# Router scores spread over the partitions by DMA instead of TensorE, in a tower with a top-k feed-forward

## The edit

The scores of batches 0 to 14 no longer go through TensorE. The sync engine's queue writes the 128x4 score tile to DRAM and reads the 512 values back to every partition of a new 128x512 tile; `count_higher` reads that tile in place of PSUM bank 4, with a stride of four elements, since the row comes back partition by partition. The last batch keeps the transposes. With bank 4 out of use there, TensorE's transposes of the embedding rows of the next batch are spread otherwise: tile 1 uses bank 5 in place of 0 and stands beside tile 0. On VectorE, `result` comes after all four score reductions, `split_v` likewise, both `rows_lo` come before `take_quad`, and some further operations of the step change places.

```diff
+        score_dram = nc.dram_tensor("score_row", [1, SEQ], F32, kind="Internal").ap()
+        score_rows = sb("score_rows", [P, SEQ])
...
-        ROWS_BANK, V_BANK = (7, 0, 7, 0), (2, 3, 5, 7)
+        ROWS_BANK, V_BANK = (7, 5, 7, 0), (2, 3, 5, 7)
...
+            def score_row(b):
+                after(sp, "score", b)
+                sp.dma_start(score_dram[0, :].rearrange("(p t) -> p t", t=TILES), score[:, :]).then_inc(s_row_out, 16)
+                after(sp, "rank", b - 1)
+                apart(sp, (s_row_out, (b + 1) * 16))
+                sp.dma_start(score_rows[:, :], score_dram[0, :].partition_broadcast(P)).then_inc(s_row_back, 16)
+
+            score_row(0)
             load_selected(0)
             store_base(0)
             with sp.Fori(1, BATCHES - 2) as b:
+                score_row(b)
                 load_selected(b)
                 store_base(b)
+            score_row(BATCHES - 2)
...
             def count_higher(b, ts):
-                after(ve, "srow_ps", b)
+                def by_tile(x):
+                    return x.rearrange("p (t x) -> p t x", x=P)
+
+                if isinstance(b, int) and b == BATCHES - 1:
+                    after(ve, "srow_ps", 0)
+                    row = ps[:, 4, :].rearrange("p (t x) -> p t x", x=P)
+                else:
+                    after_dma(ve, s_row_back, b, 16)
+                    row = score_rows[:, :].rearrange("p (x t) -> p t x", t=TILES)
...
             def step(b, last=False):    # VectorE
                 rope(b, 0)
-                split_v(b, (0,))
                 scores(b - 1, (0,))
-                if not last:
-                    result(b - 2)
                 scores(b - 1, (1,))
                 scores(b - 1, (2,))
                 scores(b - 1, (3,))
+                if not last:
+                    result(b - 2)
+                split_v(b, (0,))
                 split_v(b, (1,))
                 rope(b, 1)
                 split_v(b, (2,))
+                split_v(b, (3,))
                 count_higher(b - 1, (0,))
-                split_v(b, (3,))
                 count_higher(b - 1, (1,))
                 count_higher(b - 1, (2,))
                 take_lk(b)
                 count_higher(b - 1, (3,))
                 make_weight(b - 1)
                 make_slot(b - 1)
-                take_quad(b)
                 if more:
                     rows_lo(b + 1, 0)
+                    rows_lo(b + 1, 1)
+                take_quad(b)
+                split_kv(b)
                 mask_quad(b)
-                if more:
-                    rows_lo(b + 1, 1)
                 split_lq(b)
-                split_kv(b)
                 gate_out(b, 0)
-                if more:
-                    h_stats(b + 1, 0)
                 gate_out(b, 1)
-                split_gated(b, 0)
                 if more:
                     rows_lo(b + 1, 2)
                     rows_lo(b + 1, 3)
+                    h_stats(b + 1, 0)
+                split_gated(b, 0)
...
             def step(b, last=False):    # TensorE
                 gates(b, 0)
                 gates(b, 1)
-                score_row(b - 1)
                 if more:
                     rows_T(b + 1, 0)
+                    rows_T(b + 1, 1)
                 quad(b)
                 gates(b, 2)
                 gates(b, 3)
-                if more:
-                    rows_T(b + 1, 1)
                 kvs(b)
```

More of the change, by code:

```diff
@@ L202, in build @@
         s_pos = sem("s_pos")
+        s_row_out = sem("s_row_out")
+        s_row_back = sem("s_row_back")
         s_last_ff2 = sem("s_last_ff2")
@@ L1105, in count_higher @@
                     earlier = ties[:, SEQ - P - P * t:2 * SEQ - P - P * t]
-                    done(ve.scalar_tensor_tensor(room, ps[:, 4, :], score[:, t:t + 1], earlier, ALU.subtract, ALU.is_gt,
+                    done(ve.scalar_tensor_tensor(by_tile(room), row, score[:, t:t + 1], by_tile(earlier), ALU.subtract, ALU.is_gt,
                                                  accum_out=rank[:, t:t + 1]), "rank")
@@ L1290, in step @@
                 gate_out(b, 3)
+                split_gated(b, 2)
                 if more:
@@ L1294, in step @@
                     h_stats(b + 1, 1)
-                split_gated(b, 2)
                 split_gated(b, 3)
@@ L1312, in step @@
                 wo_stats(b, 0)
-                zT_lo(b + 1, 0)
                 split_hidden(b - 1, 1)
                 wo_stats(b, 1)
+                split_hidden(b - 1, 2)
+                zT_lo(b + 1, 0)
                 zT_lo(b + 1, 1)
-                split_hidden(b - 1, 2)
                 tail2_x(b, 0)
@@ L1368, in rows_T @@
                     bank = ROWS_BANK[t]
-                    if t == 0:
+                    if t < 2:
                         after(pe, "v", b - 1)
-                    elif t == 1:
+                    elif t == 2:
+                        after(pe, "rows_lo", b, 0)
+                    else:
                         after(pe, "gate", b - 1, 2)
-                    else:
-                        after(pe, "rows_lo", b, t - 2)
                 for c in range(EC):
@@ L1664, in first_step @@
                 embed_lo(b + 1, 1)
+                after(pe, "v", b)
                 rows_T(b + 1, 2)
@@ L1667, in first_step @@
                 outs(b, 1)
+                after(pe, "gate", b, 2)
                 rows_T(b + 1, 3)
```

## The computation

```python
scores = jnp.einsum('bsd,d->bs', hidden_states, w_router)   # one number for each token
top_scores, top_idx = jax.lax.top_k(scores, k)              # k = 256 of 512
weights = jax.nn.sigmoid(top_scores)
selected = jnp.take_along_axis(hidden_states, top_idx[:, :, None], axis=1)
h = jax.nn.gelu(jnp.einsum('bkd,df->bkf', selected, W1) + b1)
processed = jnp.einsum('bkf,fd->bkd', h, W2) + b2
# weights * processed is added back at top_idx
```

## The kernel as it stood

| what | before |
|---|---|
| time, median of 2 runs | 772.59 us (771.55 to 773.62) |
| the profiled execution: its time, its span | 771.53 us, 769.6 us |
| TensorE matmul busy | 749.4 us, 97% of the span |
| VectorE busy | 598.3 us, 78% |
| ScalarE busy | 611.2 us, 79% |
| GpSimd busy | 313.6 us, 41% |
| TensorE busy from 402 to 446 us, about one step | 44.00 of 44.00 us, granted clock 1.00 |
| L1609, score transposes, 64 of them | 9.7 us busy, each 272 ns long, overlapping |
| L1106, counts, 64 of them | 46.6 us busy, mean 746 ns |
| all waits of TensorE that the trace names | 10.8 us in the whole span, none over 1.8 us |
| VectorE waiting at L1106 for the score transposes | 10.5 us, 13 times |

### Its profile

One profiled execution on the slowest core, in us unless ns is written; L12 is line 12 of the kernel. 1 busy time (PEld: TensorE's weight loads), 2 busy tenths in 40 slices (PEclk: granted clock), 3 DMA queues, 4 the chain that ended last, 5 costly groups with the idle time before them and its releaser, 6 DMA issues. The chain is left out here.

```text
span 769.6 us, 16543 instructions
## 1 busy us (share of the span) xinstructions
PE 749.4 (97%) x5220; PEld 680.1 (88%) x5220; DVE 598.3 (78%) x1554; ACT 611.2 (79%) x1128; POOL 313.6 (41%) x338
## 2 busy tenths in 40 slices
PE   8997999999999999999999999999999999999985
PEld 6795998989899898998989899898989989898885
DVE  6789878796977879687786978869698787969772
ACT  3868888788878879787887978788887887889662
POOL 3224335252534515244361633435153352523365
PEclk9999999999999999999999999999999999999998
DMA  6501212121221112213111211302121121222213
GB/s 179 212 29 37 69 38 57 35 44 67 43 75 36 41 41 50 68 37 81 32 39 48 50 68 36 82 18 39 62 50 68 36 53 35 44 68 37 69 39 72
DMA packets 26889, 44.01 MB, mean 57 GB/s; under 512 B 3891, under 2 KB 20851, under 8 KB 26868
## 3 DMA queue, kind: packets, MB, share of 16 engines
q0 software_dynamic: 10944, 24.50, 14.6%
q1 hardware_dynamic: 15924, 19.25, 7.7%
HBM read 22.67 MB, written 21.07 MB: 57 GB/s over the span
## 5 line engine op out<-in xcount | busy, mean ns | idle before, releaser
L435 POOL TENSOR_TENSOR rstd<-arg,neg_half 128x4 f32<-128x4 f32 x48 | 58.8, 1226 | 254.3 <-DVE arg L955 244.7
L426 POOL DMA_INDIRECT rows<-in_table,ids_now x68 | 68.5, 1007 | 18.8 <-issue 18.2
L458 POOL DMA_INDIRECT by_rank<-rec,slot x64 | 64.0, 999 | 29.5 <-issue 15.4
L1053 DVE TENSOR_TENSOR gate<-ps,gate 128x512 f32<-128x512 f32 x64 | 43.6, 682 | 33.4 <-PE ps L1570 26.4
L1556 PEld LDWEIGHTS ps<-attnT,v 128*128 128x128 f32 x512 | 64.4, 191 | 3.9 <-DVE attnT L1043 1.0
L1556 PE MATMUL ps<-attnT,v 128*128 128x128 f32 x512 | 67.3, 275 | 0.5 <-DVE attnT L1043 0.5
L638 ACT ACTIVATE act<-ps,early 128x256 f32<-128x256 f32 x128 | 52.7, 462 | 16.2 <-PE ps L1484 16.2
L302 PE MATMUL ps<-ys_hi,w_hi 128*128 128x256 f32 x256 | 63.8, 284 | 0.2 <-ACT ys_hi L632 0.2
L302 PE MATMUL ps<-w_o_hi,v_or_gated_hi 128*128 128x256 f32 x256 | 62.9, 284 | 0.0
L302 PE MATMUL ps<-w_o_lo,v_or_gated_hi 128*128 128x256 f32 x256 | 62.6, 280 | 0.0
L302 PE MATMUL ps<-ys_hi,w_lo 128*128 128x256 f32 x256 | 62.4, 279 | 0.0
(11 more groups left out here) (198 smaller groups left out, 2558.3 us busy)
## 6 DMA issues: line engine op xcount, KB each, us to landing
out<-base SPq DMA_DIRECT2D x16, 512.0 KB, 3.5
by_slot<-by_rank SPq DMA_DIRECT2D x14, 258.0 KB, 2.8
rows<-in_table,ids_now POOLq DMA_INDIRECT x68, 3.7
by_rank<-rec,slot POOLq DMA_INDIRECT x64
late<-in_late SPq DMA_DIRECT2D x1, 640.0 KB, 6.0
rows<-by_rank SPq DMA_DIRECT2D x2, 258.0 KB, 2.9
v<-in_w_v SPq DMA_DIRECT2D x1, 512.0 KB, 3.5
v<-in_w_g SPq DMA_DIRECT2D x1, 512.0 KB, 6.4
```

The source lines that it names most:

```text
L426: pool.indirect_dma_start(rows[:, t, 0:ROW], None, a["table"], bass.IndirectOffsetOnAxis(ap=ids_now[:, t:t + 1].bitcast(mybir.dt.uint32), ...
L435: done(pool.tensor_tensor(rstd[i][:, :], arg[i][:, :], neg_half[:, :], ALU.pow), f"rstd{i}")
L458: pool.indirect_dma_start(by_rank, bass.IndirectOffsetOnAxis(ap=slot[:, t:t + 1].bitcast(mybir.dt.uint32), axis=0), rec[:, t, :], None,).t ...
```

## A guess before measuring

TensorE was taken to bound the kernel. With the DRAM trip hidden, 772.6 less 6.5 us for the score transposes gave 766.1 us; with a little possibly lost, the forecast was 766.5 us, range 763.5 to 774.

## Timing with the edit

Change in run time: +8.4%.

The changed kernel takes 837.72 us (837.17 to 838.27, 2 runs) against 772.59: a ratio of 1.0839, with a 95% interval from 1.0814 to 1.0863. It is 65 us slower.

A forecast was written before the change was run, and what follows sets the result against it.

The forecast's parts named there:

- TensorE bounds the kernel: Whole span: TensorE busy 97%, so time taken from its stream comes off, if nothing it needs arrives later.
- Four transposes hold the stream for 0.43 us a batch: TensorE, score transposes of 15 batches: removing them saves 0.43 us each batch, 6.5 us in all.
- The counts should stay near 0.75 us each, now reading SBUF.: VectorE's counts in each step: duration stays near 0.75 us each although the row now comes from SBUF.
- The trip takes 5.3 us from the end of the score reductions: Score row through DRAM: reductions end near 434.5, row back near 439.8, so counts slip by half a microsecond.
- About 0.7 us of slack at `lk`: Before TensorE's `lk` matmuls: about 0.7 us of slack or a little more remains, so the trip is hidden.
- The rival: DRAM write and read 3.5 us each; `lk` 1.3 us late in 14 steps; about 784 us; slower by over 2%: 0.05.
- A little may be lost at the second `rows_lo` and at the attention mask: Second `rows_lo` and attention mask, which come later now: a little of the saving may be lost; no size given.

## Afterwards

### Why the prediction was wrong

The prediction was 766.5 us, range 763.5 to 774, within 2% with a chance of 0.92; the measured time is 837.7.

The main cause: the counts, by which VectorE ranks the tokens (four in each step), became slower because of what they read, and `lk`, an operand of TensorE's attention products, stands behind three of them on VectorE. With nothing changed but the source of the row, put back from SBUF to PSUM with the transposes that fill it, while the DMA trip was still made and waited for, the kernel took 777.7 us instead of 837.7. The cost has two parts. With the table of ties (by which equal scores are ordered) permuted so that row and table are both read without a step, it took 809.5 us: 28 us belong to the 16-byte step from one element of the row to the next. With `h_plus`, GpSimd's addition beside the counts, cut to 64 of its 1024 columns as well, which leaves out part of the result, it took 774.9: 35 us belong to the hold between that addition and a count. The two shares are those of this order of removal; the time with the hold removed alone is not known, as moving the addition behind the scatters freed the counts (none over 1.15 us) but made TensorE wait for something else (841.5 us).

Step by step:

- TensorE bounds the kernel, and what is taken out of its stream comes off the time as long as nothing that it needs arrives later. Right, and its condition is what failed.
- Four transposes hold the stream for 0.43 us a batch, 6.5 us in all. Right for the undisturbed step: with 16-byte step and hold both removed, half the steps of the loop took 45.02 to 45.07 us instead of 45.49. Their mean was 45.23, so the saving was 0.26 us a step. It is not what decided.
- "The counts should stay near 0.75 us each, now reading SBUF." This is the step that failed. It took the duration of an instruction for a property of its shape, and looked neither at the new access pattern nor at who else was running. A count whose row has 16 bytes between elements took 1.12 us; the one beside GpSimd's addition took 3.1. From the first count to `lk` VectorE needed 5.14 us (472.41 to 477.55) where it needed 2.01 with the row in PSUM (441.91 to 443.92), and TensorE began the `lk` matmuls about 3 us late. The trace of the kernel before held a warning: GpSimd's 2.4 us addition began at 441.13 us, and counts at 441.47 and 442.56 lay right beside it. They ran at 0.75 us, and with the row put back in PSUM they did so again beside the full addition.
- The trip takes 5.3 us from the end of the score reductions, so that the counts slip by half a microsecond. Right in the length of the trip, and that by luck: in one step of the loop the last score reduction ended at 466.3 us, where the write was issued; the read followed 1.4 us later, where about 2 were put down for the write, and takes 4.1 in the median, where 2.8 were put down. Together that is 5.5 us, to about 471.8; the counts began at 472.41, and what held them last was a v split (VectorE's low part of `v`), not the row. VectorE waited 1.9 us for the row in the whole span.
- About 0.7 us of slack at `lk`, or a little more, as both v splits now lie ahead of the first count. The place was right, for this is where it broke; the size was not. In a step of the kernel with 16-byte step and hold removed, `lk` was ready at 443.17 us and TensorE came for it at 443.25: 0.1 us. The new order took slack away: between the last v split, which waits 0.9 us for ScalarE, and `lk` there are now three counts, where there were two. And the prediction held against that slack only the transfer, in its rival too. The rival (784 us, by slow transfers) named the right wait with the wrong cause and less than half the delay (1.3 us a step, where it was 3.0); its own terms put the counts at 442.0 us rather than 441.8.
- The clock was left out. In one step of the loop TensorE was idle from 475.2 to 478.0 us, its granted clock fell to 0.50, and the stretch of the `lk` matmuls took 1.44 us more. A third of the loss in that step is this echo of the wait. The clock fell with 13 of the 14 waits for `lk`; with the one where it stayed at 1.00 that stretch took 1.95 us, as before the change (1.94).
- A little may be lost at the second `rows_lo` and at the attention mask, which come later. It was 5 us, in the last step, where no embedding fills TensorE's gaps. The kernel with the row back in PSUM lost them too.

On the hold, the Trainium skill's page SBUF — State Buffer, section Who interferes with whom, says that a VectorE instruction with two SBUF inputs contends with a GpSimd instruction that reads SBUF, and calls the port pair that they share an exclusive lock. The traces agree on who contends: with both inputs in SBUF the second count took 3.11 us beside `h_plus` and GpSimd's addition 3.00 instead of 2.40; with the row in PSUM they took 0.75 and 2.39 side by side. That one of them stands still for the whole of the other is not shown: the count ended 0.8 us behind the recorded end of the addition, and one of its kind takes 1.1 by itself. On the step, the same page, section Door 1: The DMA port swizzle, says that SBUF has lines of 16 bytes and that each access that crosses to a new line pays a penalty. The traces agree with that: 1.12 us with 16 bytes from element to element, 0.75 without. The same note puts the stride that is free at 4 fp32 elements; read as the step from one element to the next, that does not hold here, where a step of exactly four cost 0.37 us a count.

### What to carry to other kernels

When an operand moves from PSUM to SBUF, cost its readers anew: look for the byte step between elements, count the SBUF inputs of each VectorE instruction, and look in the timeline for the GpSimd work that lies beside them. Then ask what stands behind them in the engine's order: here 0.37 us on each of three counts and 2 us on one reached TensorE through a single later instruction. A wait of TensorE of 2 to 3 us must be priced with what its clock may do afterwards: behind a wait that delayed TensorE by 2.97 us this was 1.44 us more.

### What was not expected of the hardware

- A count of 128x512 over an f32 row in SBUF took 0.74 to 0.75 us without a step and 1.10 to 1.13 us with 16 bytes between elements; from PSUM without a step 0.75.
- The granted clock was 0.50 after TensorE had been idle for 2.8 us, and stayed there for the next 3 us although TensorE was then busy throughout. The same wait of 2.82 us did not always do the same: in the step from 125.42 us the clock stayed at 1.00, and in the one from 174.10 it fell only after the `lk` matmuls had run for more than a microsecond.
- In the kernel with the permuted ties the waits for `lk` were 1.9 to 2.3 us long and the clock fell in 4 of 13 steps. The length of the wait does not tell which: it fell with waits of 2.16 and 1.89 us and did not with one of 2.29. Why in these steps is open. Each fall made the step about 1.7 us longer (48.8 instead of 47.1).
- Writing 512 scores to DRAM as 512 pieces of 4 bytes kept the read behind it from being issued for 12.6 us; as 128 pieces of 16 bytes the distance was 1.4 us.
